# Column sums accumulated in a PSUM bank of their own, and one bank fewer for the transposes

### Which function is being tuned?

```python
h = jnp.maximum(_layernorm(x), 0.0)          # x: 8 x 2048 x 128
A_norm = relu((A + A.T) * 0.5)               # A: 2048 x 2048
D = jnp.sum(A_norm, axis=1)
d = where(D > 0, D ** -0.5, 0)
L_norm = eye(N) - d[:, None] * A_norm * d[None, :]
out = x + relu(einsum('nm,bmo->bno', L_norm, h @ W))
```

### Which lines change?

The column sums of all shells accumulate in a fourth bank of `tp`, which a matmul with zeros clears once. The degree reads its column there, so the adds into `colacc` on VectorE and their semaphore are gone. T and M share the other three banks. In addition the written order of all four compute engines is another one, in the stretch of the shells: below are all of TensorE's order and the first part of VectorE's.

```diff
-    RING, DIAG, BANKS, QT, NSLOT = 79, 3, 4, 4, 4
+    RING, DIAG, BANKS, QT, NSLOT = 79, 3, 3, 4, 4
...
-        colacc = sb("colacc", [P, NB], F32)
+        zeros = sb("zeros", [P, NB], F16)
...
-        tp = psum("tp", [P, BANKS, CW], F32)
+        tp = psum("tp", [P, BANKS + 1, CW], F32)
...
         PE_ORDER = (
-            "W40 T0.0 T0.1 W20 T0.2 T0.3 T0.4 W32 T1.0 W6 T1.1 W6 P0.0 T1.2 P0.1 T1.3 P0.2 C0 M0.0 M0.1 "
-            "V8 T2.0 M1.0 T2.1 P0.3 T2.2 T2.3 V8 C1 M1.1 V7 T3.0 V2 M2.0 T3.1 P1.0 P1.1 T3.2 T3.3 P1.2 "
-            "C2 P1.3 M2.1 P2.0 T4.0 P2.1 T4.1 P2.2 P2.3 T4.2 C3 M3.0 T5.0 P3.0 P3.1 T5.1 M3.1 P3.2 T5.2 "
-            "C4 P3.3 T6.0 M4.0 T6.1 T6.2 P4.0 P4.1 P4.2 T7.0 P4.3 T7.1 C5 T7.2 P5.0 P5.1 P5.2 P5.3 M5.0 "
-            "M6.0 T8.0 C6 T8.1 C7 M7.0 T9.0 T9.1 P6.0 P6.1 P6.2 T10.0 P6.3 T10.1 C8 T11.0 P7.0 P7.1 "
-            "T11.1 P7.2 T12.0 C9 P7.3 M8.0 P8.0 P8.1 T13.0 M8.1 P8.2 C10 T14.0 P8.3 P9.0 P9.1 C11 P9.2 "
-            "M9.0 P9.3 M9.1 C12 P10.0 P10.1 M10.0 P10.2 P10.3 T15.0 C13 M10.1 M11.0 P11.0 P11.1 P11.2 "
-            "M12.0 P11.3 P12.0 P12.1 C14 P12.2 P12.3 M13.0 P13.0 P13.1 M14.0 P13.2 P13.3 P14.0 P14.1 "
+            "W40 T0.0 T0.1 V22 T0.2 T0.3 T0.4 V49 T1.0 V5 T1.1 M0.0 T1.2 P0.0 P0.1 T1.3 P0.2 P0.3 C0 "
+            "V8 T2.0 M0.1 T2.1 M1.0 T2.2 T2.3 P1.0 P1.1 P1.2 C1 T3.0 T3.1 M1.1 T3.2 P1.3 M2.0 T3.3 C2 "
+            "P2.0 P2.1 P2.2 T4.0 T4.1 M2.1 P2.3 T4.2 P3.0 M3.0 P3.1 C3 M3.1 P3.2 P3.3 T5.0 T5.1 M4.0 "
+            "T5.2 C4 T6.0 P4.0 T6.1 T6.2 P4.1 P4.2 P4.3 T7.0 M5.0 T7.1 C5 T7.2 P5.0 P5.1 P5.2 P5.3 C6 "
+            "M6.0 T8.0 T8.1 P6.0 P6.1 P6.2 P6.3 T9.0 T9.1 P7.0 P7.1 C7 M7.0 P7.2 T10.0 T10.1 C8 P7.3 "
+            "T11.0 P8.0 P8.1 P8.2 T11.1 T12.0 P8.3 M8.0 C9 M8.1 T13.0 T14.0 P9.0 P9.1 C10 M9.0 P9.2 "
+            "T15.0 M9.1 P9.3 C11 M10.0 C12 P10.0 P10.1 P10.2 M10.1 P10.3 M11.0 C13 M12.0 P11.0 C14 "
+            "P11.1 P11.2 M13.0 P11.3 P12.0 P12.1 P12.2 P12.3 M14.0 P13.0 P13.1 P13.2 P13.3 P14.0 P14.1 "
             "P14.2 P14.3 P15.0 P15.1 P15.2 P15.3 "
         ).split()
...
-        uses = [u for u in steps if u[0] in "TCM"]
+        uses = [u for u in steps if u[0] in "TM"]
...
-            def add_colsums(k):
-
-                if k == 0:
-                    dve.wait_ge(consts_done, 4)
-                else:
-                    dve.wait_ge(colacc_done, k)
-                dve.wait_ge(colsum_ready, k + 1)
-                c = colacc[:, k + 1:NB]
-                nc.vector.tensor_tensor(c, c, tp[:, bank_of("C", k), k + 1:NB], ALU.add).then_inc(colacc_done, 1)
-
             def degree(k):
 
                 dve.wait_ge(relu_done, k + 1)
                 if k >= 1:
-                    dve.wait_ge(colacc_done, k)
-                r, c, d = rowacc[:, k:k + 1], colacc[:, k:k + 1], deg[:, k:k + 1]
+                    dve.wait_ge(colsum_ready, k)
+                r, c, d = rowacc[:, k:k + 1], tp[:, BANKS, k:k + 1], deg[:, k:k + 1]
...
             diagonal(1)
             sums(2, 0)
+            g_lo0(1)
             sums(2, 1)
+            diagonal_lo(1)
             lo_half(1, 9, NB)
-            diagonal_lo(1)
-            shifts_0(1)
             sums(2, 2)
             sums(2, 3)
-            add_colsums(1)
...
                 pe.wait_ge(lo_done, k + 1)
-                bank_free(pe, "C", k)
+                pe.wait_ge(deg_done, k + 1)
+                if k == 0:
+                    pe.wait_ge(consts_done, 4)
+                    nc.tensor.matmul(tp[:, BANKS, 0:NB], ident16[:, :], zeros[:, :], start=True, stop=True)
                 for j in range(k + 1, NB):
                     for h, ones in ((0, ones_hi), (1, ones_lo)):
-                        m = nc.tensor.matmul(tp[:, bank_of("C", k), j:j + 1], block_of(k, j, h), ones[:, :],
-                                             start=(h == 0), stop=(h == 1))
+                        m = nc.tensor.matmul(tp[:, BANKS, j:j + 1], block_of(k, j, h), ones[:, :],
+                                             start=False, stop=(h == 1), skip_group_check=True)
```

ScalarE's order at the start, which the first products hang on:

```diff
             hi_half(0, 1, 8)
             relu_middle_of_0()
             relu_end_of_0()
+            hi_half(0, 8, NB)
+            diagonal_hi(0)
             norm_0(0)
```

More of the change, by code:

```diff
@@ L165, in gnn_kernel @@
         colsum_ready = sem("colsum_ready")
-        colacc_done = sem("colacc_done")
         deg_done = sem("deg_done")
@@ L273, in bank_free @@
                     pe.wait_ge(sum_done, t_before[k] + i[0] + 1)
-                elif kind == "M":
+                else:
                     pe.wait_ge(matT_stored, f_before[k] + i[0] + 1)
-                else:
-                    pe.wait_ge(colacc_done, k + 1)
         block = ctx.enter_context(nc.Block())
@@ L419, in _ @@
             nc.gpsimd.memset(minus_half[:, :], -0.5).then_inc(consts_done, 1)
-            nc.gpsimd.memset(colacc[:, 1:NB], 0.0).then_inc(consts_done, 1)
+            nc.gpsimd.memset(zeros[:, :], 0.0).then_inc(consts_done, 1)
             pool.wait_ge(consts_done, 4)
@@ L484, in _ @@
             variances(1)
+            gains_0(1)
             roots(1)
-            gains_0(1)
             g_neg0(1)
@@ L498, in _ @@
             roots(6)
+            g_neg0(6)
             variances(3)
-            g_neg0(6)
+            roots(7)
             gains_0(3)
-            roots(7)
+            g_neg0(7)
             roots(8)
-            g_neg0(7)
             g_neg0(8)
             roots(9)
+            variances(4)
             g_neg0(9)
             roots(10)
+            gains_0(4)
             g_neg0(10)
             roots(11)
-            variances(4)
-            gains_0(4)
+            roots(12)
             g_neg0(11)
-            roots(12)
+            roots(13)
             g_neg0(12)
-            roots(13)
             roots(14)
+            roots(15)
+            g_neg0(13)
             variances_1()
-            g_neg0(13)
+            g_neg0(14)
             roots_1()
-            roots(15)
-            g_neg0(14)
             scales()
@@ L719, in _ @@
             sums(0, 0)
+            sums(0, 1)
             statistics_0(0)
-            aggregate_0(0)
-            sums(0, 1)
-            shifts_0(0)
             sums(0, 2)
             sums(0, 3)
+            aggregate_0(0)
             sums(0, 4)
@@ L729, in _ @@
             positive(0)
+            shifts_0(0)
             diagonal(0)
-            diagonal_lo(0)
+            lo_half(0, 8, NB)
             sums(1, 0)
             g_lo0(0)
+            diagonal_lo(0)
             sums(1, 1)
-            lo_half(0, 8, NB)
+            statistics_0(1)
+            statistics_0(2)
+            statistics_0(3)
             sums(1, 2)
+            aggregate_0(1)
             sums(1, 3)
             lo_half(1, 2, 9)
-            statistics_0(1)
-            statistics_0(2)
-            add_colsums(0)
             degree(1)
-            statistics_0(3)
             positive(1)
-            aggregate_0(1)
+            shifts_0(1)
             diagonal(1)
             sums(2, 0)
+            g_lo0(1)
             sums(2, 1)
+            diagonal_lo(1)
             lo_half(1, 9, NB)
-            diagonal_lo(1)
-            shifts_0(1)
             sums(2, 2)
             sums(2, 3)
-            add_colsums(1)
             lo_half(2, 3, 10)
@@ L757, in _ @@
             positive(2)
-            g_lo0(1)
             sums(3, 0)
+            diagonal(2)
             sums(3, 1)
             lo_half(2, 10, NB)
-            diagonal(2)
+            g_lo0(2)
+            diagonal_lo(2)
+            sums(3, 2)
             statistics_0(4)
-            sums(3, 2)
             sums(3, 3)
[L766 to L769, removed]
             lo_half(3, 4, 11)
             degree(3)
+            positive(3)
+            statistics_0(5)
+            diagonal(3)
             statistics_0(6)
-            positive(3)
             sums(4, 0)
-            diagonal(3)
+            sums(4, 1)
+            diagonal_lo(3)
+            g_lo0(3)
             statistics_0(7)
-            sums(4, 1)
+            aggregate_0(2)
             lo_half(3, 11, NB)
-            diagonal_lo(3)
-            aggregate_0(2)
-            g_lo0(3)
             sums(4, 2)
             lo_half(4, 5, 12)
-            sums(5, 0)
+            degree(4)
             shifts_0(2)
-            add_colsums(3)
-            degree(4)
-            lo_half(4, 12, NB)
             positive(4)
             diagonal(4)
+            lo_half(4, 12, NB)
+            statistics_0(8)
+            sums(5, 0)
             sums(5, 1)
             sums(5, 2)
-            add_colsums(4)
+            g_lo0(4)
             diagonal_lo(4)
-            statistics_0(8)
-            g_lo0(4)
             statistics_0(9)
+            statistics_0(10)
+            statistics_0(11)
             sums(6, 0)
@@ L801, in _ @@
             sums(6, 1)
-            diagonal(5)
             sums(6, 2)
             lo_half(5, 6, NB)
+            diagonal(5)
             sums(7, 0)
+            g_lo0(5)
```

(179 more changed lines are left out.)

### Where does the old version spend its time?

The page is one execution under the profiler, slowest core; times in us unless marked ns, Lnnn a source line. Parts: engine busy times, 40 slices in busy tenths (PEclk is TensorE's granted clock), DMA queues, the critical chain, the costliest instruction groups (busy, mean ns, idle before and its releaser), DMA issues.

```text
span 401.5 us, 7011 instructions
## 1 busy us (share of the span) xinstructions
PE 394.0 (98%) x2601; PEld 212.6 (53%) x2601; DVE 162.1 (40%) x569; ACT 137.1 (34%) x328; POOL 108.7 (27%) x122
## 2 busy tenths in 40 slices
PE   7899999999999999999999999999999999999996
PEld 7776676545444444444444444444444444444454
DVE  1899999732057004610165004700363005600002
ACT  1898998587113110311113111301122111311121
POOL 1022246535044200451045102431045104420011
PEclk9999999999999999999999999999999999999999
DMA  8999999911500150014001130014001210010001
GB/s 246 338 324 342 338 246 211 202 23 55 157 0 28 52 132 0 28 53 128 5 16 38 48 109 0 26 52 131 0 26 52 80 52 0 28 52 28 26 26 54
DMA packets 66938, 37.64 MB, mean 94 GB/s; under 512 B 16481, under 2 KB 65121, under 8 KB 66913
## 3 DMA queue, kind: packets, MB, share of 16 engines
q1 hardware_dynamic: 66912, 37.30, 34.6%
HBM read 25.23 MB, written 8.39 MB: 84 GB/s over the span
## 4 chain that ended last, share of the span: by engine, by line
PE 95%; DMA 1%; DVE 1%; ACT 1%; SPq 0%; issue 0%; DVEq 0%
PE acc L1319 27%; PE acc L1320 27%; PE acc L1321 27%; PE tp L1289 3%; PE acc L1435 3%; PE tp L1302 2%; PE tp L1328 2%; PE tp L1327 2%; PE tp L1326 2%; PE tp L1312 1%; DMA x<-in_x_dram 1%; ACT stage L1003 1%; DVE stage L584 0%; DVE mat L644 0%; ACT mat L1077 0%
## 5 line engine op out<-in xcount | busy, mean ns | idle before, releaser
L1319 PE MATMUL acc<-mat,g 128*128 128x512 f16 x496 | 188.0, 379 | 0.2 <-DVE g L672 0.2
L1321 PE MATMUL acc<-mat,g 128*128 128x512 f16 x496 | 188.0, 379 | 0.0
L1320 PE MATMUL acc<-mat,g 128*128 128x512 f16 x496 | 188.0, 379 | 0.0
L715 DVE SCALAR_TENSOR_TENSOR stage<-stage,acc 128x512 f16<-128x512 f16 x31 | 21.2, 684 | 182.3 <-ACT stage L1091 182.3
L1321 PEld LDWEIGHTS acc<-mat,g 128*128 128x128 f16 x496 | 48.5, 98 | 58.5
L1224 ACT ACTIVATE stage<-tp,y_out 128x128 f32<-128x128 f32 x124 | 35.4, 369 | 119.8 <-PE tp L1328 117.3
L1319 PEld LDWEIGHTS acc<-mat,g 128*128 128x128 f16 x496 | 48.5, 98 | 52.1 <-issue 0.5
L1320 PEld LDWEIGHTS acc<-mat,g 128*128 128x128 f16 x496 | 48.5, 98 | 51.1
L1091 ACT ACTIVATE stage<-acc 128x512 f16<-128x512 f32 x31 | 18.5, 597 | 103.8 <-PE acc L1321 103.8
L534 POOL TENSOR_TENSOR stage<-stage 128x512 f32<-128x512 f32 x15 | 18.9, 1263 | 50.2 <-ACT stage L1224 50.2
L540 POOL TENSOR_SCALAR veps<-mv 128x16 f32<-128x16 f32 x6 | 1.6, 260 | 112.4 <-DVE mv L922 112.4
(11 more groups left out here) (84 smaller groups left out, 354.1 us busy)
## 6 DMA issues: line engine op xcount, KB each, us to landing
out_dram<-stage SPq DMA_DIRECT2D x31, 256.0 KB, 2.3
stage<-in_x_dram SPq DMA_DIRECT2D x8, 512.0 KB, 5.1
mat<-in_adj_dram SPq DMA_DIRECT2D x13, 256.0 KB, 7.4
x<-in_x_dram SPq DMA_DIRECT2D x6, 512.0 KB, 4.8
mat<-in_adj_dram SPq DMA_DIRECT2D x11, 192.0 KB, 7.3
stage<-in_adj_dram SPq DMA_DIRECT2D x3, 512.0 KB, 5.8
stage<-in_adj_dram SPq DMA_DIRECT2D x1, 960.0 KB, 7.2
stage<-in_adj_dram SPq DMA_DIRECT2D x1, 896.0 KB, 9.6
```

The costliest lines, as they stand in the source:

```text
L715: nc.vector.scalar_tensor_tensor(out=u16[:, j % 2, 1], in0=u16[:, j % 2, 0], scalar=U_DOWN, in1=acc[:, j, :], op0=ALU.mult, op1=ALU.subtra ...
L1319: nc.tensor.matmul(acc[:, j, :], g[:, par, m, 0, :], blocks(m, a, b, 0), start=(m == 0), stop=False)
L1320: nc.tensor.matmul(acc[:, j, :], g[:, par, m, 1, :], blocks(m, a, b, 0), start=False, stop=False)
L1321: return nc.tensor.matmul(acc[:, j, :], g[:, par, m, 2, :], blocks(m, a, b, 1), start=False, stop=(m == NB - 1))
```

### What were the times without the change?

| | before |
|---|---|
| median of 3 runs | 403.61 us (402.98 to 403.74) |
| profiled execution, own time | 403.37 us |
| its span in the trace | 401.5 us |
| TensorE (PE) busy | 394.0 us, 98% |
| VectorE (DVE) busy | 162.1 us, 40% |
| ScalarE (ACT) busy | 137.1 us, 34% |
| granted TensorE clock | 9 tenths or more in every slice |
| share of PE in the chain that ended last | 95% |

### Did it help?

The kernel needs nearly the same time, 0.38% more.

| | before | changed |
|---|---|---|
| median | 403.23 us (402.90 to 403.74, 7 runs) | 404.86 us (404.35 to 405.20, 7 runs) |
| ratio, 95% interval | | 1.0038 [1.0028, 1.0047] |
| span of the profiled execution | 401.5 us | 403.1 us |

A forecast was written before the change was run, and what follows sets the result against it. The prediction took TensorE's instruction count and order to bound the kernel from about 24.3 us on. Minus 0.3, minus 0.5 and plus 0.1 gave about 0.7 us less: 402.9 us, range 401.5 to 404.4.

The forecast's parts named there:

- I charge 0.1 us net for new stalls: Shell stretch: new stalls, such as a later first product of shell 0 partly hidden by fillers, add 0.1 us net.
- TensorE's instruction count and order alone set the end from 24.3 us on: After 24.3 us the chain is TensorE alone, busy 10.00 of 10 us; real idle time lies only before.
- TensorE finishes the last transposes of shell 2 at 22.44 us and stands until 24.28 us: Ramp: TensorE idles there because shell 1's column sums wait for its lo half, a 1.01 us VectorE step.
- The first products of shell 1 go ahead of the column sums of shell 1: Ramp: these products may start near 24.0 us, in place of column sums at 24.28 us, saving 0.3 us.
- Two groups of filler matmuls go: TensorE: two filler groups, 0.39 and 0.11 us of pure chain time, disappear, saving 0.5 us.
- The first product of shell 0 started 0.87 us later, which I had named: It may start later, its normalisation now behind the rest of hi half 0; 49 fillers hide part.
- The 15 column-sum adds, off VectorE, pay only as a cushion: VectorE: adds of about 0.15 us each, 2.3 us in all, leave but lie off the chain.
- The strongest way to the other side: With three transpose banks, TensorE waits for sums, shell 0's first product starts 1 us later: 405.0 us; chance slower 0.20.

### Why was the prediction wrong?

**What happened.** The kernel became 1.6 us slower, 404.86 against 403.23 us, where 0.7 us faster was forecast and the range ended at 404.4 us. Up to the first product of batch 1, TensorE did the same useful work (69.26 and 69.28 us), saved 0.27 us of fillers and stood idle 1.91 us more; the later batches took the same time in both.

**The main cause.** With the new written orders TensorE waits for VectorE at the first product of shell after shell: 2.4 us of idle in front of six first products whose last input came from VectorE, 0.10 to 0.42 us before the start, in a stretch where the kernel before stood 1.49 us in all. The prediction had put 0.1 us on all new stalls. Giving the transposes their fourth bank back does not remove these waits. In the runs with four banks the column sums went into an accumulator bank of the products and the degree took the row sum in their place, so that the results are untrue and the work is kept; in the runs with the old orders two degree operations stood earlier, so that column sums need not wait for them:

| | four banks for the transposes | three banks |
|---|---|---|
| old orders | 402.99 us, ratio 1.0002 [0.9993, 1.0011] | 405.38 us, ratio 1.0044 [1.0031, 1.0058] |
| new orders | 404.51 us, ratio 1.0031 [1.0020, 1.0042] | 404.86 us, ratio 1.0038 [1.0028, 1.0047] |

The two halves of the change don't add up. With four banks the new orders cost 1.5 us by the medians and 1.2 us by the ratios; with three they cost nothing (0.5 us less by the medians, the intervals overlap). With the old orders the lost bank costs 2.4 us by the medians and 1.7 us by the ratios; with the new ones it costs 0.35 us, not clear of noise. So the 1.6 us have no fixed share for orders and banks. What the runs show is that in the changed kernel as it stands the loss is the waits in front of first products, and that a fourth bank would not bring it back.

**What in the orders.** One part is shown. Where TensorE is free and VectorE's last operation for a shell is the lo half of g, the first product starts 0.10 us after it ends; where it is the lo half of the diagonal block, 0.25 us. The old order had g last in nine of the first ten shells, the new one in two of them. With the two exchanged in eight shells the changed kernel took 404.02 us, ratio 1.0023 [1.0013, 1.0032]: 0.8 us less by the medians, 0.6 us by the ratios, an interval that just overlaps that of the changed kernel. By the profiles about half of the gain is this effect; the other half lies in shell 1, where a sum changed its place against the two as well. Exchanged the wrong way in three shells, the kernel before took 403.55 us, ratio 1.0012 [1.0003, 1.0021], some 0.4 us more. The 0.9 us over before that are left, bank waits among them, stay open; work for x that VectorE now does up to 6.7 us earlier, while it is over 9 tenths busy, and the later first product of shell 0 (16.31 against 15.44 us) are candidates that no run isolated. Another is VectorE waiting for TensorE: directly ahead of the g of shell 9 it has the degree of shell 10 and stood 0.49 us there for the column sums of shell 9, and the first product of shell 9 then waited 0.60 us, the longest of all. The kernel before stood 0.6 us for the same column sums, but with a dozen operations between that wait and that g.

**A wait that the data doesn't ask for.** The kernel puts nearly all waits of a shell's products ahead of the first of them. By the code, from shell 4 on that product reads only columns of blocks 0 to 3, and the diagonal block lies further right; the first product that reads it comes later. In the changed kernel the lo half of g had ended 0.46 us (once 0.62 us) before the first products of shells 4, 5, 7, 8 and 9 started, and the diagonal block came last. Started 0.10 us after g, they would save about 1.5 us of idle; this is an estimate from these distances and the idle found there, and later waits may take some of it back. No run moved the wait.

**Why the orders were needed.** The new banks don't go with the old orders either. The banks alone took 407.38 us (405.92 and 406.47 us in the two of five executions with a granted clock of 1.000). TensorE stood 1.6 us at the column sums of shell 7, which must wait for the degree of shell 7 now that both use one bank, and 1.5 us at a transpose that in a ring of three waits for ScalarE's mirror copy. With two degree operations earlier it was 405.38 us, with one mirror copy earlier too 404.20 us, three moved lines that do as well as the whole new order. The Trainium skill, "PSUM — Partial Sum Buffer", "PSUM bank collisions raise a hardware error", asks for a semaphore guard by bank and quadrant even where two engines touch different columns. That is the wait of C for the degree; what would happen without it, no run here shows.

**Point by point.**

- The step that failed: "I charge 0.1 us net for new stalls", resting on the step that TensorE's instruction count and order alone set the end from 24.3 us on. TensorE alone was on the chain of the kernel before, but only just: the first products of shells 1, 2, 5 and 6 started 0.10 us after their last input. I took a full engine for one with slack behind it. Idle after 24.2 us grew by 2.36 us.
- "TensorE finishes the last transposes of shell 2 at 22.44 us and stands until 24.28 us": a wrong reading of the chain, which had left TensorE for VectorE there. Between the two TensorE made the last product of shell 0, the remaining transposes of shell 2 and eight fillers, and stood 0.27 us:

```profile
22.26 0.38 PE L1319 MATMUL acc<-mat,g 128*128 128x512 f16 x1
...
22.91 0.82 PE L1289 MATMUL tp<-ident,mat 128*128 128x128 f32 x6
23.56 0.61 PE L1355 MATMUL tp<-ident 128*128 128x128 f16 x8
```

- The first products of shell 1 go ahead of the column sums of shell 1, from near 24.0 us, for 0.3 us: the order worked. They started at 24.06 us, and the column sums found their input ready at 26.00 us. The gain, 0.22 us between two profiles, can't be told from scatter: in two profiles whose code is the same up to there (the kernel before, and that with three later exchanges) the column sums began at 24.28 and 23.90 us.
- Two groups of filler matmuls go, 0.5 us: right for these two, but over the whole order only five fillers of 129 went, 0.27 us, as others were put in earlier. The first product of shell 0 started 0.87 us later, which I had named; the fillers and idle ahead of 24.2 us still came to 0.25 us less.
- The 15 column-sum adds, off VectorE, pay only as a cushion: right. Without them and with four banks in the old orders the kernel took 402.99 us, level with before. The degree from PSUM takes no longer: 150 ns against 152.
- The strongest way to the other side, 405.0 us by bank waits and a first product of shell 0 that is 1 us later: its time was near, its mechanism only half there. From 16 us on four transposes did wait for banks, 1.3 us, and one ahead of the first product of shell 0 (0.58 us), but with the fourth bank given back the first products took over most of these waits, and 0.35 us came back.

### What carries over to other kernels?

An engine at 10.00 of 10 us may have no slack to its inputs: before giving a new order of work a price, compare the start of each step with the end of its last input, not only the idle time. A buffer taken out of a shared ring changes who waits for whom: write down for each use which use it now follows, and which engine frees that one. Where a step waits for two results of one engine, try both sequences of the two; here it was worth about 0.15 us each time TensorE stood there. Check too which of its waits the step's own operands ask for. And where two halves of a change are tested apart, test both with and without the other: here neither has a price of its own.

### What did the runs show of the hardware?

- A product that TensorE starts on a wait began 0.10 us after VectorE's g_lo0 ended, but 0.25 to 0.26 us after diagonal_lo ended (0.42 us once), and this turned with the sequence of the two. Both semaphores had changed 0.01 us after the end of the operation, so the difference arises behind them. TensorE waits for g's semaphore two places ahead of the diagonal block's. Neither result is an operand of that first matmul: the lo half of g is the stationary operand of the second, the lo half of the diagonal block lies in the moving operand of a third. What makes the difference, no run told apart.
- Product matmuls of 512 columns, each with weights of its own, followed one another every 0.216 us in both kernels, at a granted clock of 1.00. The Trainium skill, "TensorE: Matmul & The Clock Gate", "Back-to-back issue gap", gives about 216 ns for one such gap and about 131 ns sustained with a weight load each; the trace agrees with the first and not with the second.
- A matmul of one column took 0.025 us of TensorE's time in a row of such, with its own weight load, at a granted clock of 1.00, so the 240 of them cost about 6 us; it was the same in both kernels, whether they write to a ring bank or to a bank of their own.
